# The first image of a Haar, group-norm and 1x1 kernel: its own order of work, its convolution on TensorE, part of its statistics on TensorE and ScalarE

**Trace summary.** One profiled execution on the slowest core, in us unless ns is written; L12 is line 12 of the kernel. 1 busy time (PEld: TensorE's weight loads), 2 busy tenths in 40 slices (PEclk: granted clock), 3 DMA queues, 4 the chain that ended last, 5 costly groups with the idle time before them and its releaser, 6 DMA issues.

```text
span 2230.1 us, 29014 instructions
## 1 busy us (share of the span) xinstructions
PE 1896.7 (85%) x8640; PEld 838.2 (38%) x8640; DVE 1885.5 (85%) x4363; ACT 1702.1 (76%) x2398; POOL 1386.8 (62%) x1574
## 2 busy tenths in 40 slices
PE   0019989898998989899898989889898998989999
PEld 0004434343443434344343434334343443434444
DVE  8888998989988988899889899888999998898600
ACT  2758878787887978788786878878797787878833
POOL 6857757584875758487575848657585775758100
PEclk9999999999999999999999999999999999999999
DMA  8306867687786867678686877767686786768344
GB/s 317 151 0 242 279 236 273 227 285 244 274 290 230 279 228 270 234 278 277 232 282 220 285 242 274 265 225 273 230 293 236 264 283 226 276 233 288 138 151 151
DMA packets 214109, 539.67 MB, mean 242 GB/s; under 512 B 16448, under 2 KB 17344, under 8 KB 213952
## 3 DMA queue, kind: packets, MB, share of 16 engines
q1 hardware_dynamic: 213952, 537.84, 68.6%
HBM read 269.34 MB, written 268.44 MB: 241 GB/s over the span
## 4 chain that ended last, share of the span: by engine, by line
PE 24%; DMA 22%; DVE 18%; ACT 15%; issue 9%; POOLq 6%; POOL 3%; SPq 2%; DVEq 1%; ACTq 0%
PE mm L322 23%; DMA out_x<-stage 16%; DMA xs<-in_x 6%; DVE xs L669 6%; ACT stage L368 5%; POOLq L475 5%; DVE bnst L601 5%; ACT junk L376 4%; POOL lv L476 3%; ACT silu L403 3%; DVE stage L677 2%; ACT silu L406 2%; SPq L244 1%; DVE cpad L612 1%; DVE st L640 1%
## 5 line engine op out<-in xcount | busy, mean ns | idle before, releaser
L322 PE MATMUL mm<-xs,lhs 64*128 64x512 f32 x8192 | 1854.4, 605 | 126.2 <-ACT stage L368 76.1
L322 PEld LDWEIGHTS mm<-xs,lhs 64*128 64x128 f32 x8192 | 793.4, 190 | 1102.2 <-issue 870.0
L669 DVE SCALAR_TENSOR_TENSOR xs<-xs,silu 128x1024 f32<-128x1024 f32 x512 | 617.3, 1214 | 85.2 <-ACT silu L403 42.4
L479 POOL TENSOR_TENSOR u<-u,lv 128x512 f32<-128x512 f32 x512 | 652.3, 1274 | 42.6
L601 DVE BATCH_NORM_STATS2 bnst<-xs 128x6 f32<-128x512 f32 x1024 | 634.8, 681 | 33.6 <-DMA xs<-in_x 31.9
L376 ACT ACTIVATE junk<-xs 128x1024 bf16<-128x1024 f32 x512 | 538.1, 1051 | 110.8 <-DVE xs L669 89.1
L368 ACT ACTIVATE stage<-mm,bias 128x1024 f32<-128x1024 f32 x377 | 414.3, 1106 | 269.5 <-DMA out_x<-stage 134.0
L406 ACT ACTIVATE silu<-xs,pas_b,pas_s 128x1024 f32<-128x1024 f32 x384 | 455.0, 1199 | 51.6 <-DVE xs L669 15.7
L476 POOL TENSOR_SCALAR lv<-cpad,cn 128x512 f32<-128x512 f32 x512 | 356.4, 696 | 88.8 <-issue 88.8
L510 POOL TENSOR_SCALAR lv<-xs,cn 128x512 f32<-128x512 f32 x128 | 90.2, 705 | 410.1 <-DMA xs<-in_x 260.6
L403 ACT ACTIVATE silu<-u,acts 128x256 f32<-128x256 f32 x512 | 258.9, 554 | 12.7 <-POOL u L486 9.9
(11 more groups left out here) (67 smaller groups left out, 374.5 us busy)
## 6 DMA issues: line engine op xcount, KB each, us to landing
xs<-in_x SPq DMA_DIRECT2D x512, 512.0 KB, 5.9
out_x<-stage SPq DMA_DIRECT2D x512, 512.0 KB, 3.8
stage<-in_P_t SPq DMA_DIRECT2D x1, 256.0 KB, 12.5
stage<-in_mask_t SPq DMA_DIRECT2D x1, 256.0 KB, 12.8
stage<-in_eye_t SPq DMA_DIRECT2D x1, 256.0 KB, 13.0
cn<-in_params SPq DMA_DIRECT2D x1, 111.0 KB, 2.0
```

The lines of the kernel that those rows point to most:

```text
L322: last = pe.matmul(mm[m][:, bank * HALF:(bank + 1) * HALF], lhs[lanes, g, out_columns(g, m)], xs[lanes, slot(g, q, wrap), h * HALF:(h + 1) ...
L479: last = pool.tensor_tensor(acc, acc, prod, ALU.add)
L669: dve.scalar_tensor_tensor(out=x1, in0=x1, scalar=1.0, in1=silu[:, (i % 2) * CHUNK:(i % 2 + 1) * CHUNK], op0=ALU.mult, op1=ALU.add, accum_ ...
```

**Starting point.**

| what | before |
|---|---|
| median of 3 runs | 2235.17 us (2225.38 to 2235.41) |
| the profiled execution | 2231.84 us, span 2230.1 us |
| TensorE matmul busy | 1896.7 us (85%) |
| VectorE busy | 1885.5 us (85%) |
| ScalarE busy | 1702.1 us (76%) |
| GpSimd busy | 1386.8 us (62%) |
| first product of the weights | at 163.14 us |

**Computes.**

```python
# x: (16, 256, 128, 128) float32
def layer0(x):                     # _gn: 32 groups of 8 channels, over channels and pixels
    v = gn(x)
    # channels 0..63, 16 each: one Haar band (ll, lh, hl, hh), a depthwise
    # 3x3 / 1x3 / 3x1 / 3x3 convolution of it, and the inverse Haar transform
    y = concat([p_ll, p_lh, p_hl, p_hh, v[:, 64:]], axis=1)
    return x + silu(y * scale + shift)          # batch norm folded
def layer1(x):
    W = softplus(P) * mask + 1e-3 * eye         # 256 x 256
    return x + einsum('oi,bihw->bohw', W, gn(x))
out = layer1(layer0(x))
```

**Patch.** The first image gets its own tables (a Plan object, `FIRST`; all other images use `EACH`, the old ones). Its convolution is done by TensorE: ScalarE makes nine diagonal 128x128 matrices of the taps, held in the buffers of the later weights, and each pair is 9 accumulating matmuls into PSUM; VectorE adds the edge terms there. The bn_stats of groups C and D go: TensorE sums their raw chunks through the group matrix, and ScalarE squares them. The exponential and logarithm of the weights move from ahead of the first unit to step 26. The order of loads differs, and the constants grow by 64 columns. Not shown below: the Plan class, the new arguments that pass a plan, and the renumbered waits of GpSimd.

```diff
+FIRST_LOADS = (A_ORDER[0:1] + B_ORDER[0:3] + A_ORDER[1:2] + B_ORDER[3:4] + A_ORDER[2:3] + B_ORDER[4:6] +
+    A_ORDER[3:4] + B_ORDER[6:8] + A_ORDER[4:8])
+HAAR_OPEN = {2: [0], 4: [1, 2]}
+
+SIZES_AT = 25
+EXP_AT = 26
+WEIGHTS_AT = 26
+EDGES_AT = {3: [0, 1], 13: [2], 16: [3]}
...
+UNITS_0 = (B_ORDER[0:4] + A_ORDER[0:3] + B_ORDER[4:5] + A_ORDER[3:4] + B_ORDER[5:6] + C_ORDER[0:2] + B_ORDER[6:8] +
+    C_ORDER[2:3] + A_ORDER[4:6] + C_ORDER[3:5] + A_ORDER[6:7] + C_ORDER[5:8] + A_ORDER[7:8] + D_ORDER[0:8])
+EVENTS_0 = {2: 0, 8: 2, 22: 3, 25: 4, 28: 1, 31: 5}
+STATS_AT_0 = {(4, 2): 0, (13, 3): 2, (24, 0): 3, (27, 3): 4, (30, 3): 1}
+SQ_AT_0 = {5: [0, 1], 8: [2], 9: [3, 4, 5], 12: [6, 7, 8], 14: [9], 15: [10, 11], 16: [12, 13], 18: [14],
+    20: [15, 16], 23: [17, 18, 19], 25: [20], 26: [21, 22, 23], 28: [24], 29: [25, 26, 27, 28], 31: [29, 30, 31]}
+HAAR_OWN_0 = {0: [3, 4], 4: [5], 5: [6, 7]}
+HAAR_NEXT_0 = {12: [0], 16: [1], 19: [2], 29: [3]}
+BN_A_0 = {1: [4, 5, 6, 7]}
+BN_C_0 = {}
+BN_D_0 = {}
+BN_A_NEXT_0 = {18: [0], 30: [1], 31: [2, 3]}
+BN_B_NEXT_0 = {12: [0], 14: [1, 2, 3], 16: [4], 19: [5], 25: [6], 28: [7]}
+
+EARLY_AT = {2: [(2, 0), (2, 1), (2, 2)], 3: [(2, 3), (2, 4), (2, 5), (2, 6), (2, 7), (3, 0), (3, 1), (3, 2), (3, 3)],
+    4: [(3, 4)], 6: [(3, 5)], 7: [(3, 6)], 9: [(3, 7)]}
+EARLY = [item for i in sorted(EARLY_AT) for item in EARLY_AT[i]]
...
+def plan_of(image):
+    return FIRST if isinstance(image, int) and image == 0 else EACH
...
+        def tap_matrix(tap):
+
+            return lhs[:, tap // 2, tap % 2 * P:(tap % 2 + 1) * P] if tap < 8 else wt[:, 0, 0:P]
+
+        def first_pair(pb):
+            return mm[0][:, pb % URING * HALF:(pb % URING + 1) * HALF]
...
+            def early(g):
+
+                places = C_ORDER if g == 2 else D_ORDER
+                for k, (_, q) in enumerate(places):
+                    pe.wait_ge(x_in[g][q], 16)
+                    for h in range(2):
+                        last = pe.matmul(mm[1][:, (g - 2) * HALF:(g - 1) * HALF], grp,
+                                         chunk_of(g, q, 0)[:, h * HALF:(h + 1) * HALF],
+                                         start=k == 0 and h == 0, stop=k == POS - 1 and h == 1)
+                last.then_inc(early_sums, 1)
...
+            def convolve(pb):
+
+                if pb >= URING:
+                    pe.wait_ge(silu_done, FIRST.read[pb - URING])
+                pe.wait_ge(haar_done, min(2 * pb + 3, POS))
+                if pb == 0:
+                    pe.wait_ge(taps_ready, 1)
+                for tap in range(9):
+                    dy, dx = tap // 3, tap % 3
+                    last = pe.matmul(first_pair(pb).rearrange("p (i j) -> p i j", j=QW), tap_matrix(tap),
+                                     cpad[:, pb % CRING, dy:dy + BROWS, dx:dx + QW], start=tap == 0, stop=tap == 8)
+                last.then_inc(conv_done, 1)
+
+
+            convolve(0)
             pe.wait_ge(stats_in, 1)
-            pe.matmul(scratch(1)[0][:, 0:2], grp, st[:, 0:2], start=True, stop=True).then_inc(stats_out, 1)
-            period(-1, -1, False, True)
+            pe.matmul(scratch(FIRST, 1)[0][:, 0:2], grp, st[:, 0:2], start=True, stop=True).then_inc(stats_out, 1)
+            convolve(1)
+            group_stats(0, 0, True)
+            early(2)
+            convolve(2)
+            group_stats(0, 2, True)
+            early(3)
+            convolve(3)
+            group_stats(0, 3, True)
+            group_stats(0, 4, True)
+            group_stats(0, 1, True)
...
+            act.wait_ge(params_in, 16)
+            for tap in range(9):
+                last = act.activation(tap_matrix(tap), eye, ACT.Identity, scale=taps[:, tap:tap + 1])
+            last.then_inc(taps_ready, 1)
+
+            def exponentials():
+
+                act.wait_ge(weights_abs, 1)
+                act.activation(exp_sb, abs_sb, ACT.Exp, scale=-1.0).then_inc(setup_a, 1)
+                act.wait_ge(setup_a, 1)
+                act.activation(abs_sb, exp_sb, ACT.Ln, bias=1.0).then_inc(setup_a, 1)
...
+            def early_square(g, k):
+                q = (C_ORDER if g == 2 else D_ORDER)[k][1]
+                act.wait_ge(x_in[g][q], 16)
+                if early[0]:
+                    act.wait_ge(early_squared, early[0])
+                if early[1]:
+                    act.wait_ge(squared, early[1])
+                act.activation(junk[:, :], chunk_of(g, q, 0), ACT.Square,
+                               accum_out=squares[:, g, q:q + 1]).then_inc(early_squared, 1)
+                early[0] += 1
...
+                    if isinstance(N, int) and N == 0 and i == EXP_AT:
+                        exponentials()
+                    for item in EARLY_AT.get(i, ()) if isinstance(N, int) and N == 0 else ():
+                        early_square(*item)
...
-            def convolve(N, pb, first):
+            def convolve(N, pb):
...
-                        if V_BEFORE[pb] == q:
-                            convolve(N, pb, first)
+                        if V_BEFORE[pb] == q and not first:
+                            convolve(N, pb)
...
+            def first_edges(pb):
+
+                pair = first_pair(pb).rearrange("p (i j) -> p i j", j=QW)
+                left, right = slice(0, 1), slice(QW - 1, QW)
+
+                def add(lanes, rows, cols, j):
+                    v = pair[lanes, rows, cols]
+                    return dve.tensor_scalar(v, v, edge_m[lanes, j:j + 1], None, ALU.add)
+
+                dve.wait_ge(conv_done, pb + 1)
+                add(both, slice(0, BROWS), left, 0)
+                last = add(both, slice(0, BROWS), right, 1)
+                if pb in (0, PAIRS - 1):
+                    lanes, row, j = (low, slice(0, 1), 2) if pb == 0 else (high, slice(BROWS - 1, BROWS), 3)
+                    dve.drain()
+                    add(lanes, row, slice(0, QW), j)
+                    dve.drain()
+                    add(lanes, row, left, 4 + 2 * (j - 2))
+                    last = add(lanes, row, right, 5 + 2 * (j - 2))
+                last.then_inc(edges_done, 1)
...
+            def early_statistics(g, chain):
+
+                dve.wait_ge(early_sums, g - 1)
+                dve.tensor_reduce(gs[:, 0:1], mm[1][:, (g - 2) * HALF:(g - 1) * HALF], AX.X, ALU.add)
+                dve.wait_ge(early_squared, 1 + max(EARLY.index((g, k)) for k in range(POS)))
+                small(chain, dve.tensor_reduce(gs[:, 1:2], squares[:, g, :], AX.X, ALU.add))
+                dve.tensor_scalar(st[:, 0:2], gs[:, 0:2], 2.0 / PIXELS, None, ALU.mult).then_inc(stats_in, 1)
...
-                    for i in range(NU):
-                        if EVENTS.get(i - 1) == 1:
-                            scales(1, 1, chain)
-                        ahead(0, 0, i, True, chain)
-                        if EVENTS.get(i) == 1:
-                            statistics(1, chain)
-                            raw_weights()
+                    for k, item in enumerate(FIRST_LOADS[0:1 + FIRST_LOADS.index(B_ORDER[-1])]):
+                        bn(0, 0, item, chain)
+                        for q in HAAR_OPEN.get(k, ()):
+                            haar(0, q, True)
+                    statistics(1, chain)
+                    scales(FIRST, 1, 1, chain)
...
-                    for j in BN_C.get(i, ()):
+                    for j in () if first else plan.bn_c.get(i, ()):
                         bn(N, wrap_n, C_ORDER[j], chain)
-                    for j in BN_D.get(i, ()):
+                    for j in () if first else plan.bn_d.get(i, ()):
...
+                    for pb in EDGES_AT.get(i, ()) if first else ():
+                        first_edges(pb)
+                    if first and i == SIZES_AT:
+                        raw_weights()
...
+                    elif first and event in (2, 3):
+                        early_statistics(event, chain)
```

More of the change, by code:

```diff
@@ L79 @@
     A_ORDER[7:8] + D_ORDER[0:8])
[L80 to L85, removed]
+NU = GROUPS * POS
+FIRST_LOADS = (A_ORDER[0:1] + B_ORDER[0:3] + A_ORDER[1:2] + B_ORDER[3:4] + A_ORDER[2:3] + B_ORDER[4:6] +
[5 more added lines that the diff above has]
+EDGES_AT = {3: [0, 1], 13: [2], 16: [3]}
 EVENTS = {3: 0, 10: 2, 21: 3, 27: 4, 29: 1, 31: 5}
-OF_EVENT = {g: i for i, g in EVENTS.items()}
 TURN = {0: 1, 2: 2, 3: 3, 1: 4}
-PE_TURN = {g: k + 1 for k, g in enumerate(EVENTS.values())}
-PE_TURNS = len(EVENTS)
-THROUGH = 1 + max(i for i, (g, _) in enumerate(UNITS) if g < 3)
 STATS_AT = {(4, 3): 0, (12, 1): 2, (22, 0): 3, (27, 3): 4, (30, 3): 1}
@@ L121, with __init__ @@
 EDGES_FROM = 1
+class Plan:
+    def __init__(self, units, events, stats_at, sq_at, haar_own, haar_next, bn_a, bn_c, bn_d, bn_a_next, bn_b_next):
+        self.units, self.events, self.stats_at, self.sq_at = units, events, stats_at, sq_at
+        self.haar_own, self.haar_next = haar_own, haar_next
+        self.bn_a, self.bn_c, self.bn_d, self.bn_a_next, self.bn_b_next = bn_a, bn_c, bn_d, bn_a_next, bn_b_next
```

(84 more changed lines are left out.)

37 lines of the change are left out of this document (19 added, 18 removed).

**Effect.** The kernel now needs 0.93% less time.

The changed kernel took 2211.14 us (median of 7 runs, 2201.28 to 2215.45) against 2231.78 us before (7 runs, 2225.38 to 2235.74). The ratio is 0.9907, 95% interval 0.9885 to 0.9929: faster by 20.6 us. The profiled execution took 2212.81 us (span 2211.0) where the one before took 2231.84 (span 2230.1).

A forecast was written before the change was run, and what follows sets the result against it. ScalarE was to bound the prologue: first silu near 32 us, 104 us work, 13 us idle, 3 us for roots and last weights. First product at 151 or 152 us, 12 us saved: 2223 us, range 2212 to 2234.

The forecast's parts named there:

- where the time is: Only the stretch ahead of the first product, at 163.1 us before, can shorten; the 12 us expected there are kept.
- the work: Ahead of the first product, ScalarE would have 104 us of work and VectorE about 90 us.
- the idle time: Ahead of the first product, ScalarE would idle 13 us where scales are made, against about 45 us before.
- the bound: In the stretch ahead of the first product, ScalarE with 104 us of work would become the bound in VectorE's place.
- the other side: First units stall behind twelve early squares and TensorE's sums: first product at 184 us, whole 2256 us; slower given 0.06.

**Why the prediction was wrong.**

**The main cause of the outcome** is the set of tables for the first image together with the two parts moved off GpSimd and VectorE. The convolution on TensorE with the new tables brought the first product of the weights from 163.1 to 152.4 us. The statistics of two groups moved off VectorE brought it on to 143.0. With both parts but the old tables it came at 170.6 us and the whole took 2240.6 us, slower than before (ratio 1.0031); with the statistics alone in the old order, 172.7 us and 2238.9 us. So neither part is a gain by being taken off VectorE or GpSimd. The new tables start group A (the one that is convolved) earlier, put ten of the next image's bn_stats ahead of A's fourth pair, and let the early squares stand where ScalarE would wait; only with them do both parts turn into time. How much each of the three brings is open: the new order without the two parts was not run, nor the old order with the early squares put elsewhere.

**Right: where the time is.** It was said that only the stretch ahead of the first product can shorten, and that what is won there is kept. The first product moved by 20.2 us and the span by 19.1.

**Right in sum, in part by luck: the work.** ScalarE was put at 104 us of work and VectorE at 90; from the first silu to the first product the trace has 103.1 and 90.0. Two errors cancel in each. The old work was read from 36 to 160 us only, 2.9 us short of the whole stretch for ScalarE and 3.0 for VectorE. And ScalarE was to gain 24.8 us and gained 20.9; VectorE was to lose 17.8 and lost 20.4. The first silu was put at 32 us and came at 32.8. A full-height matmul of 512 columns was put at 0.9 us; it is two records in the profile, and 16 records, eight such matmuls, took 7.03 us, which is 0.88 each. TensorE's new work is 64.6 us, against 62.

**Wrong: the idle time.** This is the term that failed. ScalarE was given 13 us of idle time at the points where scales are made, and 3 us for the last roots and weights, 16 in all beyond its work. It had 7.0. The first product was put at 151 or 152 us and came at 143.0: 9 us of the 12 by which 2223 missed 2211. The other 3 us are the kernel before itself, whose median is 2231.8 us over seven runs and was 2235.2 over the three known ahead. The time fell 0.9 us below the stated range.

The idle time was put at 13 us beside the old 45 and not read from the new tables. These put twelve early squares (14.9 us) into steps 2 and 3, just where ScalarE waits for the second convolution and A's edges. With all sixteen early squares cut to 64 of 1024 columns, 12.6 us less work, the first product came at 143.4 us. That is 109.1 us after the first silu instead of 110.2, so the squares filled a hole and cost about 1 us.

**Half right: the bound.** ScalarE was said to become the bound. Up to 74 us it is not, as the run with the sixteen small squares shows. There TensorE waits 8.6 us for Haar steps of VectorE, and then works without a gap from 38.8 to 92.8 us: the scales of group C start at 70.95 us right behind the third convolution, though their input is there at 69.4; with the sixteen squares small the input was there at 67.6 and the turn came at 71.38. The prediction had TensorE's 62 us "mostly beside the others"; in this stretch they are what the others wait for. Behind 74 us ScalarE is a bound, weakly: with most of the later squares cut, 20 us less work, the first product came 3.1 us earlier (2.7 counted from the first silu), and VectorE was then busy 13.2 of the 14 us up to 132. With 13.6 us of needless bn_stats on VectorE it came 3.4 us later (4.4 from the first silu). The stretch is balanced: neither ScalarE nor VectorE alone has more than a few us to give. These three kernels ran once each, and the first silu itself lies between 31.9 and 34.3 us in them, so differences of 1 us say little.

**Not what happened, but real: the other side.** The feared case was that the early squares and the sums stall the first units, for 2256 us. In the old order the squares did, in part, with the statistics alone and with both parts: a silu came 12 us after the one ahead of it, the nine squares between them, and both kernels were slower than before. The new order avoids it: its table of units needs A's scales one step earlier and has these squares wait where the next unit would wait anyway.

**What to carry to other kernels.**

When work is taken off a full engine in a serial prologue, price the order with it: the same two parts were 7.5 us slower at the first product in the old order and 20.2 us faster in the new. Look for what was pushed to the end while another engine held the middle (here the next image's bn_stats), and move it into the hole that opens. Added work on an in-order engine is free where that engine waits and costs nearly all of itself ahead of an instruction others wait for (nine squares of 1.24 us put everything behind them some 10 us later); read the hole from the waits of that stretch, and take no share of the old idle time as the new one.

**What the runs showed of the hardware.**

The granted clock of TensorE is to be read with the durations. The kernel before shows 1.00 all through its prologue, though TensorE did next to nothing in it. The changed kernel shows 1.00 while it is busy (50 to 90 us) and 0.50, which is 1.2 of 2.4 GHz, when it is nearly idle (100 to 140 us):

```profile
50.00:90.00 40.00, 40.00 (x96) 17.78 (x95) 29.69 (x82) 38.07 (x67) 8.04 (x8) 1.00 0.54 211
100.00:140.00 40.00, 1.76 (x6) 1.50 (x6) 34.20 (x97) 36.51 (x52) 20.57 (x21) 0.50 0.00 1
```

The first sixteen records of the convolution, at 20.5 us and a shown clock of 1.00, took 8.70 us; sixteen at 38.8 us, behind 8.6 us of waiting and at a shown 0.74, took 9.74; and sixteen at 63 us, at 1.00, took 7.03. In the kernel before, the small statistics matmuls took 0.59 us a pair at a shown 1.00; in the changed kernel they take 0.28 at 71 us, right behind busy matmuls, and 0.59 at 120 us, at 0.50. So the 1.00 of an idle prologue is most likely the lack of a record and not a full clock. The drop had next to no price here: the four small pairs behind it took 0.3 us more each, and the next product waits for VectorE.

The Trainium skill, page "TensorE: Matmul & The Clock Gate", section "What's actually happening", says that the default state is throttled and activity releases the throttle. The changed kernel's windows agree, with 1.00 busy and 0.50 idle; the shown 1.00 of the idle prologue before does not, while its durations do.

The silu of group A reads PSUM now instead of SBUF: four of 256 columns took 1.91 us, and 2.04 before.

Part of what VectorE saved may come from GpSimd and not from the moved work. One VectorE instruction on the weights (two inputs, 128x512) took 1.63 us in the kernel before and 0.69 in the changed one:

```profile
124.82 1.63 DVE L594 SCALAR_TENSOR_TENSOR wt<-stage 128x512 f32<-128x512 f32 x1
```

```profile
125.70 0.69 DVE L714 SCALAR_TENSOR_TENSOR wt<-stage 128x512 f32<-128x512 f32 x1
```

Before, a GpSimd addition ran from 124.33 to 125.90 us beside it, itself 1.57 us long where its like mostly take 1.27; after, GpSimd was idle there. The Haar steps of 128x256 took 0.57 us on the mean before and 0.50 after. No run changed this alone, so that the two engines hold each other up is an inference.
